# ScalarE's activation tables loaded by hand in a four-layer, eight-core kernel

### What is the reference?

```python
x = _layernorm(x + _L0_attn_ref(x, ...))   # attention over the heads of one token: exp
x = _layernorm(x + _L0_ffn_ref(x, ...))    # 8 experts, gelu; router: gelu, softmax, top 2
x = _layernorm(x + _L1_attn_ref(x, ...))   # latent attention: exp
x = _layernorm(x + _L1_ffn_ref(x, ...))    # 2 + 8 experts, gelu; router: sigmoid, top 2
x = _layernorm(x + _L2_attn_ref(x, ...))   # selective scan: silu, softplus, exp
x = _layernorm(x + _L2_ffn_ref(x, ...))    # 1 + 8 experts, silu; router below
x = _layernorm(x + _L3_attn_ref(x, ...))   # window of 3 keys: exp
x = _layernorm(x + _L3_ffn_ref(x, ...))    # fp4 blocks, silu gate
```

```python
# L2_ffn: gates of the two best experts
gate_logits = x_flat @ gate_w.T
top_k_gates, top_k_idx = jax.lax.top_k(gate_logits, 2)
top_k_gates = jax.nn.softmax(top_k_gates, axis=1)

# L2_attn: softplus is computed from exp and ln
delta = jax.nn.softplus(dt_lo @ dt_proj_w + dt_proj_b)
A = -jnp.exp(A_log)
dA = jnp.exp(d_t[..., None] * A)
```

### What was edited?

Every table load is now written by hand, placed behind the last use of another table; the compiler places none. Exp and ln of the scan come from one set that holds both. The two dummy activations are gone. In the mixtures with a softmax router the load of gelu's set follows the exp at once, ahead of a copy that stood before it. The third mixture (f2) no longer takes exp of its logits: with the gap d between second and best logit, its gates are 0.5 - 0.5 tanh(d/2) and 0.5 + 0.5 tanh(d/2), tanh being in silu's set, and this tanh now comes behind the first hidden activation.

```diff
+EXP_SET, GELU_SET, SILU_SET = "exp_and_others", "gelu_and_others", "silu_and_others"
+SIGMOID_SET, LOG_EXP_SET = "sigmoid_and_others", "natural_log_exp_and_others"
@@ run of the blocks: what each mixture loads at its end
+            f0_setup, f0 = self.mixture(f0_room, "mlp", ACT.Gelu, 0, 2, latent=True, next_set=EXP_SET)
+            f1_setup, f1 = self.mixture(f1_room, "sigmoid", ACT.Gelu, 2, 4, rms=True, biases=True, next_set=SILU_SET)
+            f2_setup, f2 = self.mixture(f2_room, "logits", ACT.Silu, 1, 4, high_by="vector", next_set=EXP_SET)
@@ load_x
             first.scalar(act, 0)
+            act.preload_act_table_set(EXP_SET)
@@ a0, end
                     act.activation(ot[s][:], bB[s][:, 0:T], ACT.Copy).then_inc(ont_kept[s], 1)
+                    if s == 0:
+                        act.preload_act_table_set(GELU_SET)
@@ mixture, ScalarE
                 def score():
+                    if router == "mlp":
+                        act.preload_act_table_set(EXP_SET)
                     act.wait_ge(shifted, 1)
+                    if router == "logits":
+                        act.activation(th[:], gap[:], ACT.Tanh, scale=0.5).then_inc(exp_done, 1)
+                        return
                     act.activation(te[:], ta[:], ACT.Sigmoid if router == "sigmoid" else ACT.Exp).then_inc(exp_done, 1)
+                    act.preload_act_table_set(GELU_SET)
...
-                if router != "mlp":
+                if router == "sigmoid":
                     score()
...
-                    if k == 0 and router == "mlp":
+                    if k == 0 and router != "sigmoid":
                         score()
...
                 ahead(act, slice(1))
+                if next_set:
+                    act.preload_act_table_set(next_set)
@@ mixture, VectorE
                     link(v.tensor_reduce(m1[:], vals[:], AX.X, ALU.max))
+                    if router == "logits":
+                        v.tensor_tensor(gap[:], m1[:], top[:], ALU.subtract).then_inc(shifted, 1)
...
-                    link(v.tensor_tensor(s1[:], s1[:], s2[:], ALU.add))
+                    if router != "logits":
+                        link(v.tensor_tensor(s1[:], s1[:], s2[:], ALU.add))
+
+                def set_gates_of_two():
+
+                    dve.wait_ge(exp_done, 1)
+                    v.tensor_scalar(m1[:], th[:], -0.5, 0.5, ALU.mult, ALU.add)
+                    link(v.tensor_scalar(m2[:], th[:], 0.5, 0.5, ALU.mult, ALU.add))
+                    v.tensor_tensor(ta[:], s1[:], wide(m1), ALU.mult)
+                    link(v.tensor_tensor(te[:], s2[:], wide(m2), ALU.mult))
+                    for u in range(2):
+                        m = v.tensor_tensor(G[:, :, u, n_shared:NE], ta[:], te[:], ALU.add)
+                    m.then_inc(g_done, 1)
@@ a1, end
-                act.activation(self.act_pad[:], self.mhalf[:, 0:1], ACT.Sigmoid)
+                act.preload_act_table_set(SIGMOID_SET)
@@ scan (m2), ScalarE
                     act.activation(xt[:, k, :], cv[:, k, :], ACT.Silu, bias=cvec[:, k, 0:1]).then_inc(xt_done, 1)
+                act.preload_act_table_set(LOG_EXP_SET)
                 act.activation(am[:], a_log[:], ACT.Exp).then_inc(a_exp, 1)
...
                     act.activation(lw[:, k, :], en[:, k, :], ACT.Ln, bias=1.0).then_inc(lw_done, 1)
-                act.activation(loads_exp[:], cvec[:, 0, 0:1], ACT.Exp)
...
+                act.preload_act_table_set(SILU_SET)
                 for s in range(S):
                     tail[s].act(act)
```

More of the change, by code:

```diff
@@ L203, in build @@
             self.pad = c.enter_context(nc.sbuf_tensor("pad", [P, 1], F32))
-            self.act_pad = c.enter_context(nc.sbuf_tensor("act_pad", [P, 1], F32))
             self.ps = [c.enter_context(nc.psum_tensor(f"bank{i}", [P, 512], F32)) for i in range(8)]
@@ L214, in build @@
             (a1_setup, a1_late_setup), a1 = self.latent_attention(a1_room)
-            f0_setup, f0 = self.mixture(f0_room, "mlp", ACT.Gelu, 0, 2, latent=True)
+            f0_setup, f0 = self.mixture(f0_room, "mlp", ACT.Gelu, 0, 2, latent=True, next_set=EXP_SET)
             self.run(a0(self.load_x(a0_setup)), f0_setup, a1_setup, a1_late_setup)
@@ L220, in build @@
             f1_room = room("f1", "right")
-            f1_setup, f1 = self.mixture(f1_room, "sigmoid", ACT.Gelu, 2, 4, rms=True, biases=True)
+            f1_setup, f1 = self.mixture(f1_room, "sigmoid", ACT.Gelu, 2, 4, rms=True, biases=True, next_set=SILU_SET)
             self.run(a1(), f1_setup, over="f0")
@@ L228, in build @@
             f2_room = room("f2", "right")
-            f2_setup, f2 = self.mixture(f2_room, "logits", ACT.Silu, 1, 4, high_by="vector")
+            f2_setup, f2 = self.mixture(f2_room, "logits", ACT.Silu, 1, 4, high_by="vector", next_set=EXP_SET)
             self.run(m2(), f2_setup, over="f1")
@@ L700, in mixture @@
     def mixture(self, sb, router, act_fn, n_shared, ht, rms=False, biases=False, latent=False,
-                high_by="scalar"):
+                high_by="scalar", next_set=None):
         nc, I, ps, tag = self.nc, self.ins, self.ps, sb.tag
@@ L792, in main @@
             m1, m2 = sb("m1", [P, NTILE]), sb("m2", [P, NTILE])
+            if router == "logits":
+                top, gap, th = sb("top", [P, NTILE]), sb("gap", [P, NTILE]), sb("th", [P, NTILE])
             gst = sb("gst", [GU * GK, NB], F32R)
@@ L1088, in keep_logits @@
                     else:
+                        most = top if router == "logits" else m1
                         link(v.tensor_copy(V[:], logits))
-                        link(v.tensor_reduce(m1[:], V[:], AX.X, ALU.max))
-                        m = v.tensor_tensor(ta[:], V[:], wide(m1), ALU.subtract)
-                    m.then_inc(shifted, 1)
+                        link(v.tensor_reduce(most[:], V[:], AX.X, ALU.max))
+                        m = v.tensor_tensor(ta[:], V[:], wide(most), ALU.subtract)
+                    if router == "logits":
+                        link(m)
+                    else:
+                        m.then_inc(shifted, 1)
                 def choose_first():
@@ L1098, in choose_first @@
                         return
-                    dve.wait_ge(shifted, 1)
+                    if router == "mlp":
+                        dve.wait_ge(shifted, 1)
                     link(v.scalar_tensor_tensor(tb_[:], ta[:], 0.0, rank[:].unsqueeze(1).broadcast_to([P, NTILE, NR]),
@@ L1105, in choose_second @@
                 def choose_second():
-                    if router != "sigmoid":
+                    if router == "mlp":
                         dve.wait_ge(exp_done, 1)
@@ L1111, in choose_second @@
                     choose(ta, s2)
-                    link(v.tensor_tensor(s1[:], s1[:], s2[:], ALU.add))
+                    if router != "logits":
[9 more added lines that the diff above has]
+                    m.then_inc(g_done, 1)
                 def set_gates():
+                    if router == "logits":
+                        set_gates_of_two()
+                        return
                     link(v.tensor_tensor(ta[:], te[:], s1[:], ALU.mult))
-                    link(v.tensor_reduce(m1[:], (ta if router == "logits" else te)[:], AX.X, ALU.add))
+                    link(v.tensor_reduce(m1[:], te[:], AX.X, ALU.add))
                     link(v.reciprocal(m2[:], m1[:]))
@@ L1771, in main @@
             dbu, h, hc, cs = (sb(n, [P, k, NB]) for n, k in (("dbu", RD), ("h", RH), ("hc", RC), ("cs", 2)))
-            y, diag, loads_exp = sb("gated", [P, NCH, NB]), sb("diag", [P, NCH, P]), sb("loads_exp", [P, 1])
+            y, diag = sb("gated", [P, NCH, NB]), sb("diag", [P, NCH, P])
             bX, bZ, bDBL, bDP, bB, bC, bY = (4, 7), (5, 6), 0, (4, 7), (0, 1), (2, 3), (5, 6)
```

### What did one profiled run look like?

The page is one execution under the profiler, slowest core; times in us unless marked ns, Lnnn a source line. Parts: engine busy times, 40 slices in busy tenths (PEclk is TensorE's granted clock), DMA queues, the critical chain, the costliest instruction groups (busy, mean ns, idle before and its releaser), DMA issues. The chain is left out here.

```text
span 472.1 us, 6909 instructions; the slowest of 8 cores (468.9 to 472.1 us)
## 1 busy us (share of the span) xinstructions
PE 419.7 (89%) x2358; PEld 317.5 (67%) x2358; DVE 385.3 (82%) x761; ACT 233.9 (50%) x411; POOL 202.9 (43%) x188
## 2 busy tenths in 40 slices
PE   8989899879999998989999975988878999987993
PEld 7867577658889898868888741222246888865673
DVE  5977498778988855389999689999977999868795
ACT  3350775134444435378887186555515777423120
POOL 2855135244544531524664351777732466322101
PEclk9997999999999999999999997899999999999798
DMA  6660200050000001027230060000002230000000
GB/s 152 190 207 2 89 1 1 4 190 1 0 1 1 3 1 46 0 90 178 90 103 1 0 180 0 1 0 0 1 0 92 89 119 0 1 1 1 1 1 22
DMA packets 11131, 21.97 MB, mean 47 GB/s; under 512 B 3060, under 2 KB 5784, under 8 KB 11032
## 3 DMA queue, kind: packets, MB, share of 16 engines
q1 hardware_dynamic: 10440, 18.76, 13.1%
q0 software_dynamic: 512, 2.62, 2.2%
q10 hardware_dynamic: 144, 0.15, 0.1%
HBM read 21.26 MB, written 0.26 MB: 46 GB/s over the span
## 5 line engine op out<-in xcount | busy, mean ns | idle before, releaser
L1178 DVE TENSOR_TENSOR f_hl<-bank,f_hh 128x512 fp32r<-128x512 f32 x92 | 63.1, 689 | 3.6 <-ACT f_hh L918 1.2
L861 POOL TENSOR_TENSOR f_w_l<-f_w_in,f_w_h 128x1024 fp32r<-128x1024 f32 (+1 forms) x19 | 41.1, 2165 | 47.2 <-ACT f_w_h L884 47.2
L284 PE MATMUL bank<-still 128*128 128x256 bf16 x394 | 51.9, 286 | 1.4 <-POOL still L324 1.1
L1805 POOL TENSOR_TENSOR m_hc<-m_h,m_cs 128x512 f32<-128x512 f32 x31 | 39.4, 1271 | 23.8 <-DVE m_h L1974 23.8
L1169 DVE CAST f_hh<-bank 128x512 fp32r<-128x512 f32 x66 | 45.5, 689 | 3.6 <-ACT bank L907 2.0
L284 PEld LDWEIGHTS bank<-still 128*128 128x128 bf16 x394 | 39.6, 103 | 10.7 <-issue 3.3
L1896 PE MATMUL bank<-m_hc,idF 128*128 128x512 f32 x64 | 37.0, 670 | 9.9 <-POOL m_hc L1805 9.9
L1380 POOL TENSOR_TENSOR a_up_in<-a_up_in 128x256 f32<-128x256 f32 x32 | 24.0, 763 | 47.9 <-DVE a_up_in L1643 47.8
L871 POOL TENSOR_TENSOR f_acc<-f_acc,f_tmp 128x512 f32<-128x512 f32 x20 | 25.9, 1296 | 41.5 <-DVE f_tmp L1140 41.5
L62 PE MATMUL bank<-f_hh,f_w_h 128*128 128x512 f32 x92 | 38.0, 413 | 4.7 <-DVE f_hl L1178 4.7
L1974 DVE TENSOR_TENSOR_SCAN m_h<-bank,m_dbu 128x512 f32<-128x512 f32 x32 | 38.8, 1216 | 0.0
(11 more groups left out here) (377 smaller groups left out, 1093.2 us busy)
## 6 DMA issues: line engine op xcount, KB each, us to landing
f_w_in<-in_f_w SPq DMA_DIRECT2D x19, 512.0 KB, 5.5
a_up_in<-in_a_up SPq DMA_DIRECT2D x5, 512.0 KB, 8.1
f_w_in<-in_f_w SPq DMA_DIRECT2D x8, 256.0 KB, 4.9
f_sel<-in_f_sel POOLq DMA_DIRECT2D x3, 512.0 KB, 9.9
m_sel<-in_m_sel POOLq DMA_DIRECT2D x1, 1024.0 KB, 11.7
a_fw_in<-in_f_w SPq DMA_DIRECT2D x1, 576.0 KB, 6.1
a_cs<-in_a_cs SPq DMA_DIRECT2D x2, 256.0 KB, 7.8
a_wout<-in_a_wout SPq DMA_DIRECT2D x1, 512.0 KB, 11.9
```

The source lines that it names most:

```text
L284: self.nc.tensor.matmul(bank[:, 0:T], self.still[:, 0:P], self.still[:], start=True, stop=True)
L861: pool.tensor_tensor(w_l[:, e % WR, :], w_in[:, e % RAW, :], w_h[:, e % WR, :].bitcast(F32), ALU.subtract).then_inc(w_low, 1)
L1178: v.tensor_tensor(hl[:, k % HR, :], hidden, hh[:, k % HR, :].bitcast(F32), ALU.subtract).then_inc(h_split, 1)
L1805: pool.tensor_tensor(hc[:, q % RC, :], h[:, q % RH, :], cs[:, n % 2, :], ALU.mult).then_inc(hc_done, 1)
```

### How fast was the old version?

| | |
|---|---|
| time, median of 3 runs | 473.35 us (473.19 to 473.82) |
| span of the profiled execution, slowest core | 472.1 us |
| spans of the 8 cores | 468.9 to 472.1 us |
| TensorE matmul busy | 419.7 us, 89% |
| VectorE busy | 385.3 us, 82% |
| ScalarE busy | 233.9 us, 50% |
| GpSimd busy | 202.9 us, 43% |
| table loads on ScalarE | 14, each 1283 ns |

### What was predicted before the run?

A load was taken to cost time only where the next engine waits for ScalarE at its end. Terms 0.6 + 0.15 - 0.1 = 0.65 us (0.14%) gave 472.7 us, range 471.5 to 473.5 us.

### Did it help?

Change in run time: +0.23%.

The changed kernel takes 474.56 us (median of 12 runs, 474.15 to 475.54) against 473.40 us before (12 runs, 472.76 to 474.25). The ratio is 1.0023, with an interval of 1.0015 to 1.0031: slower by 1.16 us. The forecast was 472.7 us.

What follows compares the result with a forecast made beforehand.

Steps and rivals of the forecast that it cites:

- a later idle stretch of VectorE absorbs most: 0.1 us lost: In f0, gelu's load ahead of the copy delays the first split about 0.9 us; VectorE's later idle time leaves 0.1 us lost.
- it expected GpSimd to slow VectorE in a3: In a3, GpSimd starts its products sooner and may slow VectorE beside it; the gain was taken as 0.6 us.
- the mechanism: In a3, the exp load held up the path; VectorE's 0.77 us idle before its sum of exponentials goes, taken as 0.6 us.
- m2: right: In m2's preparation, three loads removed or moved gain 0, since ScalarE has 2.3 us of slack before VectorE reads the logarithms.
- f2: right: In f2, VectorE's first cast stood behind its own routing steps, of which the change saves one: 0.15 us gained.
- The way to the other side that was named: Slower case: f2's tanh wait and f0's delayed split open TensorE gaps that nothing absorbs, 474.4 us; chance of slower 0.06.

### Why was the prediction wrong?

The forecast was 472.7 us, from three terms: 0.6 us gained in the last attention block (a3), 0.15 us gained in the third mixture (f2), 0.1 us lost in the first mixture (f0), and nothing for the loads of the scan block (m2). Measured was 474.56 us against 473.40 us.

- **The main cause is f0, and the step that failed is "a later idle stretch of VectorE absorbs most: 0.1 us lost".** f0 became 2.1 us longer on every core (40.63 to 42.72 us). The prediction saw the delay of VectorE's first split, from the gelu load that moved ahead of a copy, and put it at 0.9 us; it was 1.17 us, counted from the block's start. The idle stretch that was to absorb it was there, 0.78 us before VectorE's second split, and it was used up: with the collision below taken away, f0 was only 0.3 us longer than before. What the step put at nothing was the collision. VectorE's small routing steps now came 1.17 us later and GpSimd's splits of the expert weights, which follow ScalarE, 0.24 us sooner. The two met: two steps of 0.19 us, both with two inputs in SBUF, took 1.30 and 1.08 us, until GpSimd's split was over, on all eight cores. With GpSimd made to wait until the gates were done, and the load left where the change has it, f0 took 40.97 us and the kernel 472.00 us: the collision costs 1.75 us of f0. With the load put back behind the copy, f0 took 40.35 us and the kernel 471.04 us.
- **The question was near at hand.** The prediction had noted a small cast in the scan block (128x8 elements) stretched to 2.37 us, which ran while GpSimd made a split (279.80 to 282.15 us; what stretched the cast was not tested), and it expected GpSimd to slow VectorE in a3. It did not ask what GpSimd would be doing beside f0's routing once ScalarE's order had changed.
- **A second part, not in the prediction at all, is TensorE's clock in a1.** The latent attention takes 110.1 us instead of 108.7 us on a core where TensorE is granted half clock (1.2 GHz) for some microseconds from about 105 us on, behind pauses of 0.79 and 0.97 us. Before, three cores had this, none of them the slowest; in the changed kernel four had it, and they are the four that end last. That the change made it more frequent is not shown. With the pauses filled by 17 dummy matmuls and f0 left long, all eight cores took 108.7 to 108.8 us and the kernel 473.55 us. Why the stretch falls on some cores and not on others is not settled: the pauses are as long on all eight cores, and the stretch was there on six cores with f0 at 40.97 us, and on none with f0 at 40.35 us.
- **a3: the mechanism was right, the size too small.** The term was 0.6 us; measured are 1.7 us in the mean of eight cores. VectorE's idle 0.77 us before its sum of exponentials went as forecast. But GpSimd did not slow VectorE down as feared: the product behind the first sum took 0.42 us instead of 0.70 us, and the second half's sum came 1.17 us sooner. And TensorE had more of the full clock behind it: the 16 dummy matmuls at the end of a3, 3.62 us on five of eight cores before, took 1.91 us on three cores and 2.5 to 3.2 us on five. With the load put back alone the block and its follower took 49.24 us, against 49.28 us before and 47.62 us in the changed kernel, and the kernel 476.42 us.
- **m2: right.** Three of the loads left a place where ScalarE had 2.3 us of slack, and the scan starts 21.4 to 22.7 us into the block in both kernels. Only the slack grew, to 4.5 us.
- **f2: right.** 0.15 us was forecast from one saved routing step; the first cast comes 0.15 us sooner after the logits, and the block is 0.1 us shorter.
- **The way to the other side that was named** (the tanh's wait and the delayed split in f0 opening gaps on TensorE, 474.4 us) has nearly the time, but that is luck: the third mixture with the tanh lost nothing (63.85 us before, 63.76 us after), and the delayed split did most of its harm through GpSimd.

The sum with the measured terms: 2.1 us lost in f0, 1.7 us gained in a3 and f3, 0.1 us gained in f2, which makes 0.3 us lost, and up to 1.4 us more on a core that also has the stretch at half clock, which the slowest core of before had not. The measured 1.16 us lies between 0.3 and 1.7 us. With the pauses in a1 filled the kernel took 0.7 to 1.0 us less, which is the stretch's share as far as these runs show it.

### What carries over to other kernels?

Removing a table load from ScalarE is worth something only where another engine waits at its end: nothing for three loads in the scan block, 1.6 us for one load in the last attention block, where VectorE had waited 0.77 us and what followed moved too. Put a hand-placed load behind every copy that another engine waits for: the kernel before made its copy with the table of exp still set. Ahead of the copy, the load cost 0.6 us by itself, and 1.75 us more by what it shifted. When the order on one engine changes, list for every engine that hangs on it what it will then be doing side by side, above all small VectorE steps with two SBUF inputs beside long GpSimd ones.

### What did the runs show of the hardware?

- A VectorE step of 0.19 us with two inputs in SBUF took 1.30 us when it started 0.05 us after a GpSimd split of 1.29 us, and ended with it; a VectorE split with one input in a PSUM bank kept 0.69 us inside such a split (58.42 to 59.11 us, GpSimd from 57.91 to 59.17 us).
- A table load of 1.28 us held ScalarE for no longer than that: the next activation started 1.31 us after the end of the one before.
- With one table load put back in a3, VectorE stood idle for 0.77 us and TensorE's output matmuls came 1.1 us later; the 16 dummy matmuls behind them took 3.62 us on five of eight cores, all at half clock. Without the load no core was at half clock for all of them: 1.91 us on three cores, 2.5 to 3.2 us on five.
- 17 dummy matmuls in pauses that sum to 2.55 us left a1 as long as it was where the clock had been full (108.7 us with and without them), and on all eight cores a1 then took 108.7 to 108.8 us, against 110.1 us on the four cores at half clock without them.
